# Edge features in two transfers of five chunks per turn, and row indices in full lines of sixteen, in a one-core graph layer

## What was changed

Within the turns the ten edge loads of 40 KB become two transfers of five chunks each: the first half of turn s+1 is loaded at chunk 5 of turn s, and the second half of turn s at its own start, each behind one wait on `u_ready`. For this `edge` has ten slots and one for the side chunk; `lo_p`, which is used only in the early stage, moves into an unused part of `table_T`. SyncE's 112 rows are seven batches of 16 in place of nine of 13, all behind chunks of the turn before, none at the head of the next. ScalarE issues 16 rows in place of 11, in the places of its nine lines that were padding. The stage of side chunks before the turns keeps its edge loads of one chunk.

```diff
--- before.py
+++ after.py
@@ -34,6 +34,7 @@
 P = 128
 T = 5
 SLOTS = 5
+SIDE_EDGE = 2 * SLOTS
 RAW = 10
 W = 64
 NP = 125
@@ -49,7 +50,7 @@
 HALVES = [(0, 7), (7, 14)]
 TURN = 2
 SPARE, SPARE2 = 1, 9
-SP_ROWS = 117
+SP_ROWS = 112
 ACT_ROWS = P - SP_ROWS
 SP_PARTS = 4
 BATCHES = 9
@@ -57,12 +58,13 @@
 LIST = BATCHES * LINE
 
 
-def portions(n):
-    ends = [n * i // BATCHES for i in range(BATCHES + 1)]
-    return [(ends[i], ends[i + 1]) for i in range(BATCHES)]
-
-
-SP_AT, COLS_AT = portions(SP_ROWS), portions(P)
+def portions(n, batches):
+    ends = [n * i // batches for i in range(batches + 1)]
+    return [(ends[i], ends[i + 1]) for i in range(batches)]
+
+
+SP_BATCHES = SP_ROWS // LINE
+SP_AT, COLS_AT = portions(SP_ROWS, SP_BATCHES), portions(P, BATCHES)
 ACT_AT = []
 for first, end in COLS_AT:
     taken = ACT_AT[-1][1] if ACT_AT else 0
@@ -183,7 +185,7 @@
         dst_all = sb("dst_all", [P, NT], I32)
         rel = dst_all[:].bitcast(F32)
         idx = sb("idx", [P, SLOTS, T], I32)
-        edge = sb("edge", [KE + 1, MIX, P])
+        edge = sb("edge", [KE + 1, 2 * SLOTS + 1, P])
         rows = sb("rows", [P, MIX, T * H])
         COLS = TURNED * P // 2
         table_T = sb("table_T", [P, COLS])
@@ -199,7 +201,8 @@
         sums = sums_all[0:H + 1, :]
         t_all = sums_all[0:NP, 0:NJ * H]
 
-        lo_p = sb("lo_p", [P, NCH])
+        lo_p = table_T[:, RAW * T * H // 2 + NCH:RAW * T * H // 2 + 2 * NCH]
+        assert RAW * T * H // 2 + 2 * NCH <= COLS - RAW * T * H
         hi_p = sb("hi_p", [P, NCH])
         lo_q = sb("lo_q", [Q, QS])
         hi_q = sb("hi_q", [Q, QS])
@@ -268,6 +271,7 @@
         lane_hot_ready, burst_done, picked_ready, dense_ready, dense_z_ready = (
             sem("lane_hot_ready"), sem("burst_done"), sem("picked_ready"), sem("dense_ready"), sem("dense_z_ready"))
         edge_landed = [sem(f"edge_landed{s}") for s in range(MIX)]
+        half_landed = [sem(f"half_landed{s}") for s in range(2)]
         rows_landed = [sem(f"rows_landed{s}") for s in range(SLOTS)]
         sp_list_landed, act_list_landed = sem("sp_list_landed"), sem("act_list_landed")
         part_landed, part2_landed, parity_landed = sem("part_landed"), sem("part2_landed"), sem("parity_landed")
@@ -381,7 +385,7 @@
             return rows[e:e + 1, SLOTS, FAR].bitcast(U8)
 
         def sp_rows_landed(q):
-            return 16 * sum(hi - lo for i, (lo, hi) in enumerate(SP_AT) if i * SP_PARTS // BATCHES == q)
+            return 16 * sum(hi - lo for i, (lo, hi) in enumerate(SP_AT) if i * SP_PARTS // SP_BATCHES == q)
 
         LAST_ROW = (N - 1) * 4 * H
 
@@ -402,7 +406,7 @@
                 sp.dma_start(edge[0:KE, k, :], edge_t[n]).then_inc(edge_landed[k], 16)
 
             def load_side_edges(m):
-                sp.dma_start(edge[0:KE, SLOTS, :], side_edge_t[m]).then_inc(edge_landed[SLOTS], 16)
+                sp.dma_start(edge[0:KE, SIDE_EDGE, :], side_edge_t[m]).then_inc(edge_landed[SLOTS], 16)
 
 
             sp.dma_start(side_all[:, 0:FIRST_SRC], side_t[:, 0:FIRST_SRC]).then_inc(first_src_landed, 16)
@@ -448,6 +452,12 @@
                 sp.wait_ge(u_ready, c + 1)
                 load_edges(n + SLOTS, k)
 
+            def load_half(s, half):
+                n = super_main(s, half * SLOTS)
+                lo = SLOTS - half * SLOTS
+                sp.dma_start(edge[0:KE, lo:lo + SLOTS, :],
+                             edge_t[bass.ds(n, SLOTS)].rearrange("n k p -> k n p")).then_inc(half_landed[half], 16)
+
             def refill_side(m, c):
                 sp.wait_ge(u_ready, c + 1)
                 load_side_edges(m + 1)
@@ -492,8 +502,8 @@
                         sp.wait_ge(msg_ready, super_chunk(b - 1, TURN) + 1)
                     sp.nop(nofuse=True)
                 for j, row in enumerate(registers(mybir.EngineType.SP, sp_list[0:1, i * LINE:i * LINE + hi - lo], LAST_ROW)):
-                    sp.dma_start(slot_row(lo + j), row_at(row)).then_inc(sp_far_landed[i * SP_PARTS // BATCHES], 16)
-                if i == BATCHES - 1:
+                    sp.dma_start(slot_row(lo + j), row_at(row)).then_inc(sp_far_landed[i * SP_PARTS // SP_BATCHES], 16)
+                if i == SP_BATCHES - 1:
                     load_list(b + 1)
 
             def load_slab(u):
@@ -556,10 +566,13 @@
             sp.wait_ge(raw_turned, RAW)
             for j in range(PRE):
                 n = SLOTS * RAW + j
-                refill(n, ring(n), PRE0 + j)
+                if n + SLOTS < MAIN0:
+                    refill(n, ring(n), PRE0 + j)
+                if j == 1:
+                    load_half(0, 0)
                 if j >= PRE - STEPS:
                     next_key(0, j - (PRE - STEPS))
-                if 2 <= j < 1 + BATCHES:
+                if 2 <= j < 2 + SP_BATCHES:
                     fetch_rows(0, j - 2, first=True)
 
             def super_round(s, last=False):
@@ -568,15 +581,17 @@
                     if d is None:
                         refill_side(s + RAW, super_chunk(s, p))
                         continue
-                    if not last or d < SLOTS:
-                        refill(super_main(s, d), ring(MAIN0 + d), super_chunk(s, p))
+                    if d == 0:
+                        sp.wait_ge(u_ready, super_chunk(s, 0))
+                        load_half(s, 1)
+                    if d == SLOTS and not last:
+                        sp.wait_ge(u_ready, super_chunk(s, p))
+                        load_half(s + 1, 0)
                     if not last:
                         next_key(s + 1, d)
-                    if d == 0:
-                        fetch_rows(s, BATCHES - 1)
                     if d == 1 and not last:
                         load_parity(s + 1)
-                    if not last and p > TURN:
+                    if not last and TURN < p <= TURN + SP_BATCHES:
                         fetch_rows(s + 1, p - TURN - 1)
 
             with sp.Fori(0, S - 1) as s:
@@ -921,15 +936,17 @@
                                  stop=True).then_inc(u_ready, 1)
 
             def super_edge_part(s, d, at):
-                edge_part(2 * s + (MAIN0 + d) // SLOTS, ring(MAIN0 + d), at)
+                pe.wait_ge(half_landed[d // SLOTS], 16 * s + 16)
+                nc.tensor.matmul(ps_edge[at][:, 0:T * H], edge[:, (d + SLOTS) % STEPS, :], w_edge[:], start=True,
+                                 stop=True).then_inc(u_ready, 1)
 
             def dense_edge_part(b, at, far=True):
                 pe.wait_ge(edge_landed[SLOTS], 16 * b + (16 * RAW + 16))
                 if not far:
-                    nc.tensor.matmul(ps_edge[at][:, 0:T * H], edge[:, SLOTS, :], w_edge[:], start=True,
+                    nc.tensor.matmul(ps_edge[at][:, 0:T * H], edge[:, SIDE_EDGE, :], w_edge[:], start=True,
                                      stop=True).then_inc(u_ready, 1)
                     return
-                nc.tensor.matmul(ps_edge[at][:, 0:T * H], edge[:, SLOTS, :], w_edge[:], start=True, stop=False,
+                nc.tensor.matmul(ps_edge[at][:, 0:T * H], edge[:, SIDE_EDGE, :], w_edge[:], start=True, stop=False,
                                  skip_group_check=True)
                 pe.wait_ge(cols_ready, BATCHES * b + BATCHES)
                 nc.tensor.matmul(ps_edge[at][:, GAP], cols[:], fold[:], start=False, stop=True,
@@ -943,7 +960,7 @@
                 last.then_inc(raw_turned, 1)
                 z = ps_edge[place(SLOTS)]
                 pe.wait_ge(edge_landed[SLOTS], 16 * i + 16)
-                nc.tensor.matmul(z[:, 0:T * H], edge[:, SLOTS, :], w_edge[:], start=True, stop=False,
+                nc.tensor.matmul(z[:, 0:T * H], edge[:, SIDE_EDGE, :], w_edge[:], start=True, stop=False,
                                  skip_group_check=True).then_inc(u_ready, 1)
                 pe.wait_ge(raw_copied, (i + 1) * (1 + T % 2))
                 for q, cols in RAW_PAIRS:
@@ -1033,7 +1050,10 @@
             end = load_first(PRE0)
             for j in range(PRE):
                 n = SLOTS * RAW + j + 1
-                edge_part(n // SLOTS, ring(n), (j + 1) % 2)
+                if n < MAIN0:
+                    edge_part(n // SLOTS, ring(n), (j + 1) % 2)
+                else:
+                    super_edge_part(0, 0, (j + 1) % 2)
                 first, end = end, load_end(PRE0 + j)
                 if j >= PRE - STEPS:
                     burst(0, j - (PRE - STEPS))
@@ -1123,7 +1143,7 @@
 
             dve.wait_ge(dst_landed, 16)
             by_chunk = dst_all[:].rearrange("p (c t) -> p c t", t=T)
-            nc.vector.tensor_reduce(lo_p[:], by_chunk, AX.X, ALU.min).then_inc(ends_ready, 1)
+            nc.vector.tensor_reduce(lo_p, by_chunk, AX.X, ALU.min).then_inc(ends_ready, 1)
             nc.vector.tensor_reduce(hi_p[:], by_chunk, AX.X, ALU.max).then_inc(ends_ready, 1)
 
             dve.wait_ge(w_landed, W_LANDED)
@@ -1534,7 +1554,8 @@
     pad = rows_of[:, 0:1]
     far = []
     for lo, hi in SP_AT:
-        far += [rows_of[:, lo:hi]] + [pad] * (LINE - (hi - lo))
```

(2 more changed lines are left out.)

## The program it belongs to

```python
def _L0_gnn_ref(node_features, edge_features, edge_index, W1, b1, W2, b2, W3, b3, ln_scale, ln_bias):
    src, dst = (edge_index[0], edge_index[1])
    src_feat = node_features[src]
    msg = jnp.concatenate([src_feat, edge_features], axis=-1)
    msg = jax.nn.gelu(msg @ W1 + b1)
    msg = msg @ W2 + b2
    agg = jax.ops.segment_sum(msg, dst, num_segments=node_features.shape[0])
    upd = jnp.concatenate([node_features, agg], axis=-1)
    h = upd @ W3 + b3
    mu = jnp.mean(h, axis=-1, keepdims=True)
    var = jnp.mean(jnp.square(h - mu), axis=-1, keepdims=True)
    h = (h - mu) * jax.lax.rsqrt(var + LN_EPS) * ln_scale + ln_bias
    h = jax.nn.gelu(h)
    return h + node_features

h = jnp.maximum(_layernorm(x, axis=-1), 0.0)
x = x + _L0_gnn_ref(h, edge_attr_16, edge_index, W1, b1, W2, b2, W3, b3, ln_scale, ln_bias)
```

## The kernel as it stood

| | before |
|---|---|
| median of 3 runs | 3689.67 us |
| the profiled execution's own time | 3690.53 us |
| its span | 3688.8 us |
| PE busy (mean granted clock) | 3110.9 us, 84% (0.893) |
| GpSimd busy | 2638.6 us, 72% |
| VectorE busy | 1725.3 us, 47% |
| ScalarE busy | 1713.3 us, 46% |
| chain that ended last | SyncE 59%, issue 21%, PE 9%, GpSimd 8% |
| the chain's largest lines | SPq L495 37% (rows), SPq L372 13% (register loads), POOL L632 7%, SPq L402 5% (edge loads) |
| DMA issues | 5850 rows by SyncE, 550 rows by ScalarE, 564 edge loads of 40 KB, 2720 indirect |

### One profiled run, no edit

How to read it: one execution, slowest core, us unless ns; L and a number is a source line. 1 busy time by engine, 2 the same in 40 slices (tenths; PEclk the granted TensorE clock), 3 DMA queues, 4 the chain that set the end, 5 groups by cost and what they waited for, 6 DMA issues and landing times.

```text
span 3688.8 us, 97025 instructions
## 1 busy us (share of the span) xinstructions
PE 3110.9 (84%) x18915; PEld 1871.2 (51%) x18916; DVE 1725.3 (47%) x3773; ACT 1713.3 (46%) x7701; POOL 2638.6 (72%) x2795
## 2 busy tenths in 40 slices
PE   2556798989898989899898989898989898989896
PEld 2444454545555555555554545454545455555556
DVE  5533344444444444444444444454444444444445
ACT  3322344545454545454454545454545454545432
POOL 7777777777777777777777777777777777777760
PEclk8555799999999999999999999999999999999995
DMA  7223211111111111111111111111111111111113
GB/s 211 62 66 91 56 43 40 42 40 41 40 41 39 41 40 38 41 38 41 38 42 39 41 39 41 39 41 39 41 39 41 39 41 40 38 41 38 41 37 70
DMA packets 214114, 176.72 MB, mean 48 GB/s; under 512 B 85927, under 2 KB 155561, under 8 KB 213446
## 3 DMA queue, kind: packets, MB, share of 16 engines
q0 software_dynamic: 89360, 94.15, 11.9%
q1 hardware_dynamic: 123265, 79.91, 8.0%
q10 hardware_dynamic: 1202, 0.17, 0.0%
HBM read 157.71 MB, written 16.25 MB: 47 GB/s over the span
## 4 chain that ended last, share of the span: by engine, by line
SPq 59%; issue 21%; PE 9%; POOL 8%; DVE 1%; DMA 1%; DVEq 1%; POOLq 0%; ACT 0%; ACTq 0%
SPq L495 37%; SPq L372 13%; POOL rows L632 7%; PE psum L997 5%; SPq L402 5%; PE psum L967 1%; POOL table_T L621 1%; SPq L483 1%; PE psum L1069 1%; SPq L464 1%; PE psum L920 1%; DMA table_T<-in_x,side_all 0%; SPq L405 0%; SPq L448 0%; SPq L477 0%
## 5 line engine op out<-in xcount | busy, mean ns | idle before, releaser
L632 POOL DMA_INDIRECT rows<-table,idx x2720 | 2578.4, 948 | 939.3 <-issue 770.1
L997 PE MATMUL psum<-region 128*128 128x448 bf16 x10710 | 2178.7, 360 | 1.2 <-issue 1.2
L997 PEld LDWEIGHTS psum<-region 128*128 128x128 bf16 x10710 | 1069.8, 100 | 1068.7 <-issue 178.2
L721 ACT ACTIVATE cols<-table_T,parity 128x1 f32 x6400 | 1235.3, 280 | 789.0 <-issue 786.6
L967 PE MATMUL psum<-hot,msg 128*65 128x64 f32 x6250 | 534.0, 239 | 437.6 <-DVE hot L1221 435.6
L967 PEld LDWEIGHTS psum<-hot,msg 128*65 128x65 f32 x6250 | 510.8, 153 | 585.6 <-DVE hot L1221 509.5
L1221 DVE TENSOR_TENSOR hot<-dst_all,psum 128x320 f32<-128x320 f32 x625 | 304.8, 488 | 599.6 <-issue 599.5
L1286 DVE TENSOR_TENSOR region<-region,psum 128x896 bf16<-128x896 int32 x510 | 551.0, 1080 | 0.0
L920 PE MATMUL psum<-w_edge,edge 81*128 81x320 f32 x1128 | 485.8, 516 | 14.6 <-issue 14.4
L757 ACT ACTIVATE msg<-rows 128x320 f32<-128x320 f32 x564 | 261.1, 463 | 484.8 <-DVE rows L1199 353.3
L1235 DVE TENSOR_TENSOR sums_all<-sums_all,psum 65x64 f32 x625 | 136.2, 218 | 747.9 <-PE psum L967 737.0
(11 more groups left out here) (140 smaller groups left out, 637.2 us busy)
## 6 DMA issues: line engine op xcount, KB each, us to landing
rows<-table SPq DMA_DIRECT2D x5850, 0.2 KB
rows<-table,idx POOLq DMA_INDIRECT x2720, 2.4
edge<-in_edge_t SPq DMA_DIRECT2D x564, 40.0 KB
region<-key_dram SPq DMA_DIRECT2D x51, 256.0 KB
rows<-table ACTq DMA_DIRECT2D x550, 0.2 KB
region<-key_dram SPq DMA_DIRECT2D x51, 64.0 KB
parity<-parity_dram SPq DMA_DIRECT2D x100, 32.0 KB, 2.5
region<-table SPq DMA_DIRECT2D x7, 448.0 KB, 4.3
```

Of the source, the lines that this page charges most:

```text
L632: nc.gpsimd.indirect_dma_start(out=rows[:, k, t * H:(t + 1) * H], out_offset=None, in_=table[0:N, :], in_offset=bass.IndirectOffsetOnAxis( ...
L721: one = nc.scalar.activation(cols[:, e:e + 1], table_T[:, bass.ds(node, 1)], ACT.Copy, scale=parity[:, e:e + 1])
L997: last = nc.tensor.matmul(ps_dense[t][:, 0:G * H], lane_hot[half][:, a - lo, :], lanes[:, a, piece, :], start=(a == 0 and piece == 0), sto ...
```

## On the chip

New time over old: 0.9672, so faster.

| | before | after |
|---|---|---|
| median | 3689.34 us (3688.74 to 3694.21) | 3570.05 us (3565.07 to 3572.53) |
| ratio | | 0.9672, 95% interval 0.9655 to 0.9689 |
| the profiled execution's span | 3688.8 us | 3565.8 us |
| PE busy (granted clock) | 3110.9 us, 84% (0.893) | 3127.8 us, 88% (0.914) |
| GpSimd busy | 2638.6 us, 72% | 2641.6 us, 74% |

A forecast was written before the change was run, and what follows sets the result against it. SyncE's stream was taken to bound the turns before, GpSimd's gathers (60.3 us) after: 2.5 us a turn over 49 turns is 122 us, 3690 - 122 = 3568 us, plus 4 us gives 3572 us, range 3555 to 3605 us.

The forecast's parts named there:

- SyncE's stream sets the pace: In the turns before the change, SyncE goes from batch to batch with no wait, 6.0 us each; a turn is 62.8 us.
- The saving ends at the next engine, GpSimd: In the turns after the change, GpSimd binds at 60.3 us, so a turn gives back 2.5 us, not 7.
- 7.3 us from SyncE in a turn: SyncE's work per turn: about 7.8 us taken away, less 0.5 us for longer register loads.
- 62.8: Turn before the change, in us, from 49 lists between 489.5 and 3504.7 us.
- the 0.4 us that was added for the turning of GpSimd's loop: GpSimd's turn: 48 gathers, one every 1.25 us, with 0.4 us for the loop's turn, are 60.3 us.
- The stages before and behind the turns stay: Outside the turns: no time gained or lost before or behind them.
- The 4 us that were added for gathers that wait behind an index copy: GpSimd in the turns: 4 us added to 3568 us for gathers still waiting here and there.
- 55.5 us: SyncE's stream per turn after the change: some 55.5 us left.
- The term for rows and register loads: SyncE per turn: five issues save 1.6 us, two batch heads 3.0 us; longer register loads cost 0.5 us.
- The term for the edge loads: SyncE per turn: eight edge issues fewer with their gaps, 8 x 0.4 = 3.2 us saved.
- ScalarE, some 54 us, does not bind: ScalarE's turn: nine chunks of about 5.5 us and two light ones, with five more row issues of 0.38 us.
- The rival: ScalarE's five added rows delay messages and index copies; turn 63.3 us, time about 3715 us; slower given 0.03.

## Looking back

### Why the prediction was right

**The main cause.** A turn of eleven chunks was as long as SyncE's instruction stream, 62.6 us with no wait in it from 1000 to 3000 us. The change shortened the stream to 50.8 us (a turn of 59.93 us less 9.1 us of waits), and the turn then became as long as GpSimd's 48 gathers of 1.247 us, 59.9 us. Two gathers taken from every turn made the changed kernel 97 us faster (3570.05 to 3472.86 us) and the kernel before no faster (ratio 1.0009), so the pace passed from SyncE to GpSimd.

**"SyncE's stream sets the pace": right.** VectorE had stood 301.6 us in all for the side chunk's rows, which SyncE issues, and after the change stood no time for them. With SyncE as it was, two gathers less a turn gave nothing, and with only its edge loads put into two transfers, which takes work from no other engine, the kernel gained 3.2%.

**"The saving ends at the next engine, GpSimd": right, and it made the number.** The forecast took 7.3 us from SyncE in a turn but counted only 2.5 us of them as gain; measured were 11.8 us taken and 2.68 us gained. With the row indices changed alone the kernel took 3572.34 us, with the edge loads changed alone 3572.45 us, and with both 3570.05 us beside another run of the kernel before; the ratios are 0.9679, 0.9678 and 0.9672 with intervals that overlap. The row indices alone take 3.3 us a turn from SyncE, the edge loads alone 7.8 us; either is more than the 2.7 us that lay between SyncE and GpSimd, so the second of them to be made brings nothing measurable.

**The size: 3572 us forecast, 3570.05 us measured, from terms that were each a little off.** That the sum came within 2 us is luck, as its errors offset each other. The turn before is 62.61 us, not 62.8: the forecast divided the stretch of SyncE's list loads, and between the first two of them lie 73.9 us (489.6 to 563.5 us), in which SyncE still waited for 11.5 us. The turn after is 59.93 us, not 60.3: the 0.4 us that was added for the turning of GpSimd's loop does not exist. The idle time between two gathers was 0.30 to 0.32 us around the loop's branch too, before the change and after it. Together that makes 129 us over 48 turns where 122 us over 49 had been written. "The stages before and behind the turns stay" missed by 5.7 us: at the end of the turns 3.0 us went back, and the turns began 2.7 us later. For the first of these the traces suggest a reason: before, GpSimd had got ahead of the slower turns, and the last chunks found their rows waiting. In the chain of the last two gaps between side chunks TensorE's burst had 52% before (3506 to 3613 us), and after it has 10% and GpSimd's gathers 51% (3380 to 3490 us). For the 2.7 us no run names a cause. In the four other kernels that start came 0.7 to 3.0 us later than before too, and 0.7 us is that of the changed kernel with two gathers less, so part of it may be scatter between executions. The 4 us that were added for gathers that wait behind an index copy were not owed, since no gather of the turns did; they stood by chance in the place of most of the 5.7 us.

**What was left of SyncE's stream was mis-sized, at no cost.** 55.5 us had been forecast and 50.8 us were measured. The term for rows and register loads held: they took 49.4 us of a turn before and 45.4 us after, 4.0 us less where 1.6 + 3.0 - 0.5 = 4.1 us were forecast. The term for the edge loads was too small: ten of them with their waits took 6.2 us of a turn and the two take 1.2 us, 5.0 us less where 8 x 0.4 = 3.2 us were forecast. And one term was missing. From the branch at the end of a turn to the first instruction of the next SyncE took 2.5 us before (median from 1000 to 3000 us), and 3.0 us with the row indices changed alone; with the edge loads changed alone and after the whole change it took 0.2 us. None of this moved the time, as GpSimd's 59.9 us stood above either figure.

**"ScalarE, some 54 us, does not bind": right, by less than it seemed.** With two gathers taken from every turn of the changed kernel the turn stopped at 58.0 us, with 62% of the chain on ScalarE and its queue and 17% on TensorE. The rival, that ScalarE's turn grows to 63.3 us by its five more rows and the kernel gets slower, was 5 us away; the margin below GpSimd, which the forecast had put at 6 us, was 1.9 us. The sum of ScalarE's chunks had left out its waits: some 8 us a turn in that kernel, of which about 6 us lie behind one of TensorE's bursts.

**How the profile pointed there.** The Trainium skill (Perfetto Trace Analysis, section Identifying the Most-Contended Engine) says to find the binding engine by occupancy, and to judge TensorE by its weight loads and its share of peak. Here the busy shares before were GpSimd 72%, TensorE's weight loads 51% and its matmuls 84%, and SyncE, whose stream was full, has none; the chain with SyncE at 59% and its timeline showed it. In its section DMA Optimizations that page of the Trainium skill says that balancing DMAs over the engines that can issue them may help where descriptor generation is the bottleneck. The run with the row indices changed alone (3572.34 against 3691.54 us) fits it but does not separate it: that change moves 5 of 117 rows a turn to ScalarE and also drops two batches. The Trainium skill's advice (DMA: Bandwidth & Descriptors, section Rules for kernel authors) to coalesce many small transfers into one large one agrees: with the edge loads changed alone the kernel took 3572.45 us, and a load of five chunks is issued in 0.34 us where one of one chunk took 0.32 us. What it saved here is SyncE's time to issue.

### What to carry to other kernels

Before pricing a saving on the engine that sets the pace, work out the turn of the next engine from its own spacing (48 gathers x 1.247 us) and count the saving only down to there; here 11.8 us a turn were taken from SyncE and the turn got 2.7 us shorter. An engine that only issues shows in no busy share, so read its timeline: a stream without a wait is full. When two parts of a change relieve the same engine, ask whether one of them is enough, and which leaves more room; here SyncE stands idle for 5.2 us a turn with the edge loads changed alone and for 0.8 us with the row indices changed alone.

### What the runs showed of the hardware

The turning of SyncE's loop was not a fixed price. From the branch to the next instruction it took 2.5 us before and 3.0 us with the row indices changed alone, and 0.2 us with the edge loads changed alone and after the whole change (medians from 1000 to 3000 us). One turn of the kernel before and then one of the changed kernel (the row of the branch, then of the first instruction; duration ns, then start us):

```profile
L582 SPq COMPARE_BRANCH  x1: 58/58/58, 2057.0 to 2057.0; - x1
L582 SPq FUSED_REGOPS  x1: 50/50/50, 2059.4 to 2059.4; - x1
```

```profile
L597 SPq COMPARE_BRANCH  x1: 45/45/45, 2049.1 to 2049.1; - x1
L597 SPq FUSED_REGOPS  x1: 50/50/50, 2049.3 to 2049.3; - x1
```

The page's row for one instruction queue goes with it. In the kernel before and with the row indices changed alone it reads

```profile
q14 instruction: 270, 2.21, 0.2%
```

and after the change

```profile
q14 instruction: 29, 0.24, 0.0%
```

(packets, MB); with the edge loads changed alone it has 30 packets. That is 241 packets less, some five a turn, in just those kernels whose edge loads of a turn are two. SyncE runs 309 instructions a turn in the kernel before and 297 with the row indices changed alone, and 277 with the edge loads changed alone and 265 after the whole change. That the shorter loop no longer has to be fetched anew in each turn fits both rows, but no run varied the length of the loop alone, and the cause is argued, not shown. It is not what made the kernel faster: with the row indices changed alone the turning still cost 3.0 us, and the kernel took 3572.34 us.
